# Reordered attention units, with row work moved off the boundary before the FFN

### What does this kernel compute?

```python
x = x + L0_attn(layernorm(x))   # causal, 16 heads of 16, x is 2 x 1024 x 256
x = x + L0_ffn(layernorm(x))    # ternary weights, silu(x W1) * (x W3), then W2, hidden 682
x = x + L1_attn(layernorm(x))   # rope, ALiBi, tanh cap, 32 heads, 8 groups
x = x + L1_ffn(layernorm(x))    # softmax-gated mix of 8 low-rank experts

# L0_attn
scores = einsum('bhqd,bhkd->bhqk', q, k) / sqrt(HD)
scores = where(tril(ones((s, s))), scores, -inf)
out = einsum('bhqk,bhkd->bhqd', softmax(scores), v)
return out.transpose(0, 2, 1, 3).reshape(b, s, d) @ wo.T
```

### What was edited?

- The units go in the order (0,0), (0,1), (1,0), (1,1), (2,0), (3,0), (2,1), (3,1), so that the first 512 rows are complete two units before the end. The DMA moves of quads 2 and 3 are issued earlier.
- The plan places the projection of pairs 0 and 1, their residual, and the normalisation of the first 512 rows (root, normalise, turn, low) among the work of the last two units.
- The last unit's output is copied out of PSUM and nothing more. Its turn and division, the projection of pairs 2 and 3 and their residual stand in the FFN's first three chunks; the second 512 rows are normalised after chunk 3 instead of before chunk 0.
- Banks come from the plan, with the reader that each use must wait for, in place of a fixed alternation: couples take the two freest of 4, 5, 6, and once the maxima are over, of 0 to 6.
- The filler matmuls at the attention's end are gone. `kl` and `out_sb` outlive the attention.

The diff, cut to its core; the signatures and the bookkeeping of the plan are left out:

```diff
+    bank_free, reader, taken = [0.0] * 7, [None] * 7, {}
...
+    def pick(choice):
+
+        return min((max(bank_free[b] for b in banks), banks) for banks in choice)
+
+    def score_banks():
+
+        if next_couple == 0:
+            return [(4, 5)]
+        spare = range(4) if next_max[0] > last_unit else ()
+        return [tuple(sorted([*spare, 4, 5, 6], key=lambda b: (bank_free[b], b))[:2])]
+
+    def take(entry, banks):
+
+        taken[entry] = (banks, tuple(reader[b] for b in banks))
...
+        if pairs and first_half in out_done:
+            what = ("turn_pair", pairs[0])
+            choices.append((max(pe, out_done[first_half], pick(homes(what))[0]), 1, *what))
...
+        if step:
+            ready = max(pe, step[0])
+            if step[1] == "turn_rows":
+                ready = max(ready, pick(homes(step[1:]))[0])
+            choices.append((ready, 0, step[1], 0))
...
-        if next_project == projections and (next_couple == 0 or next_mix == len(groups)) and start - pe > BUSY + HOP:
+        if next_project == projections and next_couple == 0 and start - pe > BUSY + HOP:
...
-    UNITS = [(quad, half) for quad in range(QUADS) for half in range(HALVES)]
+    UNITS = [(0, 0), (0, 1), (1, 0), (1, 1), (2, 0), (3, 0), (2, 1), (3, 1)]
...
-        slot = lambda n: psum[:, 2 * (n % 2):2 * (n % 2) + 2, :]
-        ring_bank = lambda step, n: psum[:, 4 + step % RING, 0:n]
+        banks_of = lambda *what: BANKS[what][0]
+
+        def slot(n):
+
+            at = banks_of(*ITEMS[n])
+            return psum[:, at[0]:at[-1] + 1:max(1, at[-1] - at[0]), :]
+
+        score_bank = lambda c, par, n: psum[:, banks_of("couple", c)[par], 0:n]
...
+                move_quad(2, Q)
                 for u in range(1, NU):
                     put_max(sp, u)
-                    if u < 5:
-                        move_quad(2 + (u - 1) // 2, (Q, K)[(u - 1) % 2])
+                    for quad, which in {1: [(2, K)], 2: [(3, Q), (3, K)]}.get(u, ()):
+                        move_quad(quad, which)
...
-                        if rest == ["out", LAST]:
-                            invert_rows(nc, dve, next_rows, 0)
-                            normalise_rows(nc, dve, next_rows, 0, next_xn)
-                            low_rows(nc, dve, next_rows, 0, LAST_NORM)
+                        {"max": take_max, "turn": turn_max, "out": take_out, "scale": take_scale}[rest[0]](n, *rest[1:])
+                    elif kind == "project_pair":
+                        add_pair(*rest)
+                    elif kind == "normalise":
+                        invert_rows(nc, dve, next_rows, 0)
+                        normalise_rows(nc, dve, next_rows, 0, next_xn)
+                    elif kind == "low":
+                        low_rows(nc, dve, next_rows, 0, row_banks())
...
-                            if u == LAST:
-                                root_rows(nc, act, next_rows, 0)
-                    elif kind == "item" and rest[0] == "pair":
-                        j = rest[1]
-                        act.wait_ge(filled, number["pair", j] + 1)
-                        if j >= 2:
-
-                            act.wait_ge(projected, j - 1)
-                        nc.scalar.activation(turned_sb[:, j % 2, :], slot(number["pair", j])[:, 0, :], ACT.Copy).then_inc(copied, 1)
-                high_rows(nc, act, next_rows, 0, LAST_NORM)
+                    elif kind == "turn_pair":
+                        j = rest[0]
+                        act.wait_ge(pairs_turned, j + 1)
+                        nc.scalar.activation(turned_sb[:, j % 2, :], pair_banks("turn_pair", j)[0], ACT.Copy).then_inc(copied, 1)
+                    elif kind == "root":
+                        root_rows(nc, act, next_rows, 0)
+                    elif kind == "turn_rows":
+
+                        for quad_moved in moved[3:5]:
+                            act.wait_ge(quad_moved, MOVES)
+                        high_rows(nc, act, next_rows, 0, row_banks())
...
+                def wait_banks(*what):
+
+                    for reader in BANKS[what][1]:
+                        if reader is None:
+                            continue
+                        by, nth = reader
+                        if by == "exp":
+                            pe.wait_ge(exps_done, nth + 1)
+                        elif by == "pair":
+                            pe.wait_ge(added, nth + 1)
+                        elif by == "low":
+                            pe.wait_ge(next_rows["low_ready"], 1)
+                        else:
+                            pe.wait_ge(free, nth + 1)
+
                 def item(n, kind, of, i=None):
                     bank = slot(n)
-                    if n >= 2:
-
-                        pe.wait_ge(free, n - 1)
+                    wait_banks(*ITEMS[n])
...
-                        if rest == ["pair", 3]:
-                            turn_rows(nc, pe, next_rows, 0, next_xn, ident, LAST_NORM)
...
+                def finish_context():
+
+                    dve.wait_ge(out_turned, 1)
+                    view = OUT_BANK.rearrange("p (b h d) -> p b h d", b=4, h=QUAD)
+                    nc.vector.reciprocal(recip[:, :, :], view[:, :, :, HD0]).then_inc(recip_done, 1)
+                    dve.wait_ge(recip_done, 1)
+                    to = context[:, :, QUAD * HD0 * LAST_QUAD:QUAD * HD0 * (LAST_QUAD + 1)]
+                    nc.vector.tensor_tensor(to.rearrange("p b (h d) -> p b h d", h=QUAD), view[:, :, :, 0:HD0],
+                                            recip[:, :, :].unsqueeze(3).broadcast_to([P, 4, QUAD, HD0]), ALU.mult)\
+                        .then_inc(context_done, 1)
+
+                def add_pair(j):
+
+                    first = TT // 2 + 2 * j
+                    dve.wait_ge(projected, j + 1)
+                    pair = x[:, first:first + 2, :]
+                    nc.vector.tensor_tensor(pair, PAIR_BANKS[j].rearrange("p (t d) -> p t d", t=2), pair, ALU.add)\
+                        .then_inc(rows_added, 1)
+                    dve.wait_ge(rows_added, j + 1)
+                    for t in range(first, first + 2):
+                        measure_rows(nc, dve, rows, t)
...
-                invert_rows(nc, dve, rows, 1)
-                normalise_rows(nc, dve, rows, 1, xn)
+                finish_context()
...
+                        if i == 0 and c in (1, 2):
+                            add_pair(c - 1)
+                        if i == 0 and c == SECOND_ROWS:
+                            invert_rows(nc, dve, rows, 1)
+                            normalise_rows(nc, dve, rows, 1, xn)
...
-                root_rows(nc, act, rows, 1)
...
+                        if n == 0:
+                            for j in range(2):
+                                act.wait_ge(pairs_turned, j + 1)
+                                nc.scalar.activation(turned_sb[:, j, :], PAIR_BANKS[j], ACT.Copy).then_inc(copied, 1)
+                        if n == SECOND_ROOT:
+                            root_rows(nc, act, rows, 1)
...
+                def turn_out():
+
+                    for b in range(4):
+                        last = nc.tensor.transpose(OUT_BANK[:, b * P:b * P + P], out_sb[:, 1, b * P:b * P + P], ident[:, :])
+                    last.then_inc(out_turned, 1)
+
+                def turn_pair(j):
+
+                    pe.wait_ge(context_done, 1)
+                    for t in range(2 * j, 2 * j + 2):
+                        for k in range(KC):
+                            at = DM * (t % 2) + k * P
+                            last = nc.tensor.transpose(PAIR_BANKS[j][:, at:at + P], context[:, t, k * P:k * P + P], ident[:, :])
+                    last.then_inc(pairs_turned, 1)
+
+                def project_pair(j):
+
+                    pe.wait_ge(copied, j + 1)
+                    for t in range(2):
+                        for k in range(KC):
+                            at = DM * t + k * P
+                            last = nc.tensor.matmul(PAIR_BANKS[j][:, DM * t:DM * t + DM], turned_sb[:, j, at:at + P],
+                                                    wo_sb[:, k, :], start=(k == 0), stop=(k == KC - 1))
+                    last.then_inc(projected, 1)
...
+                        if n == 0:
+                            turn_out()
                         up(i, c, 1)
+                        if n == 0:
+                            turn_pair(0)
+                            turn_pair(1)
+                        if n in (1, 2):
+                            project_pair(n - 1)
```

More of the change, by code:

```diff
@@ L160, in merge @@
     turns, outs = [], []
-    tail = [("pair", j) for j in range(4)]
+    pairs, step = [0, 1], None
     scales = [("scale", n) for n in range(3)]
-    to_project, what_slot = [], {}
+    to_project = []
     last_unit = len(units) - 1
+    first_half = max(u for u, (_, half) in enumerate(units) if half == 0)
     group_last = {last: g for g, (_, _, _, last) in enumerate(groups)}
@@ L176, in merge @@
```

(96 more changed lines are left out.)

77 lines of the change are left out of this document (48 added, 29 removed).

### Where does the old version spend its time?

The page is one execution under the profiler, slowest core; times in us unless marked ns, Lnnn a source line. Parts: engine busy times, 40 slices in busy tenths (PEclk is TensorE's granted clock), DMA queues, the critical chain, the costliest instruction groups (busy, mean ns, idle before and its releaser), DMA issues. The chain is left out here.

```text
span 418.6 us, 7004 instructions; the slowest of 8 cores (402.9 to 418.6 us)
## 1 busy us (share of the span) xinstructions
PE 383.6 (92%) x2642; PEld 238.9 (57%) x2642; DVE 290.2 (69%) x495; ACT 218.3 (52%) x369; POOL 130.3 (31%) x112
## 2 busy tenths in 40 slices
PE   9989898999999998989899899499899999999986
PEld 9754445435445353426788677366465565565575
DVE  2556867768787882212666778619999999997763
ACT  1321241476776767455357646376465555678421
POOL 0009994000000000000076202226574565577300
PEclk9998755599999999865999999889999999999999
DMA  7675220440440000000390036613634844631010
GB/s 160 191 205 123 52 45 1 74 81 3 78 78 3 4 2 4 0 2 0 78 395 34 2 86 145 171 40 83 148 80 100 245 97 116 151 90 44 25 52 25
DMA packets 21741, 34.62 MB, mean 83 GB/s; under 512 B 5128, under 2 KB 12296, under 8 KB 21580
## 3 DMA queue, kind: packets, MB, share of 16 engines
q1 hardware_dynamic: 20908, 33.38, 31.7%
q10 hardware_dynamic: 800, 0.80, 0.8%
HBM read 14.96 MB, written 0.72 MB: 37 GB/s over the span
## 5 line engine op out<-in xcount | busy, mean ns | idle before, releaser
L603 ACT ACTIVATE a_probs<-psum 128x512 f32<-128x512 f32 (+2 forms) x160 | 80.2, 555 | 57.6 <-PE psum L670 32.2
L496 DVE TENSOR_REDUCE a_part_max<-psum 128x2 f32<-128x1024 f32 (+2 forms) x80 | 86.4, 1114 | 18.5 <-PE psum L670 9.6
L1277 ACT ACTIVATE arena<-psum 128x896 f32<-128x896 f32 (+4 forms) x48 | 38.9, 810 | 47.4 <-PE psum L1546 46.8
L1243 POOL TENSOR_TENSOR arena<-arena,keep_sb 128x128 f32<-128x128 f32 x64 | 51.1, 816 | 30.6 <-ACT arena L1299 30.6
L1367 DVE TENSOR_TENSOR arena<-arena 128x896 f32<-128x896 f32 (+6 forms) x52 | 48.2, 927 | 3.5 <-PE psum L1567 1.2
L662 PE MATMUL psum<-a_q,a_k 50*128 50x512 f32 (+3 forms) x192 | 45.4, 483 | 5.7 <-ACT a_probs L603 5.3
L752 PE MATMUL psum<-a_probs,a_values 128*17 128x512 f32 (+3 forms) x384 | 47.7, 576 | 1.2 <-ACT a_out_sb L615 1.2
L662 PEld LDWEIGHTS psum<-a_q,a_k 50*128 50x128 f32 x192 | 20.5, 210 | 44.6 <-ACT a_probs L603 41.6
L1919 POOL CAST keys_hh<-arena 112x1024 fp32r<-112x1024 f32 x1 | 1.0, 1038 | 141.6 <-DMA arena<-key_aux 141.6
L662 PE MATMUL psum<-a_k,a_q 48*128 48x512 f32 (+3 forms) x192 | 42.9, 478 | 1.9 <-DVEq L515 0.8
L1545 PE MATMUL psum<-queries,keys_hh 128*128 128x512 f32 (+4 forms) x96 | 37.1, 391 | 6.6 <-DMA queries<-a_q_low 5.9
(11 more groups left out here) (191 smaller groups left out, 695.8 us busy)
## 6 DMA issues: line engine op xcount, KB each, us to landing
keys_hh<-a_k_high SPq DMA_DIRECT2D x26, 128.0 KB, 2.3
queries<-a_q_high SPq DMA_DIRECT2D x26, 128.0 KB, 2.4
a_raw<-w SPq DMA_DIRECT2D x3, 768.0 KB, 10.2
arena<-wq SPq DMA_DIRECT2D x1, 2048.0 KB, 11.8
a_wo<-wo SPq DMA_DIRECT2D x8, 256.0 KB, 3.9
queries<-a_q_low SPq DMA_DIRECT2D x13, 128.0 KB, 2.4
keys_la<-a_k_low SPq DMA_DIRECT2D x12, 128.0 KB, 2.4
rows<-x SPq DMA_DIRECT2D x4, 256.0 KB, 7.9
```

The costliest lines, as they stand in the source:

```text
L496: nc.vector.reduce_max(part_max[:, u % 2, s, :, pair:pair + per, qb], scores, AXIS.X).then_inc(free, 1)
L603: nc.scalar.activation(to[:, pair:pair + per, par, :], ring_bank(step, per * (512 - q0)).rearrange("k (b n) -> k b n", b=per), ACT.Exp, sc ...
L1243: nc.gpsimd.tensor_tensor(part, part, keep[:, :].unsqueeze(1).broadcast_to([P, REP, OB]), ALU.mult).then_inc(masks_done, 1)
L1277: nc.scalar.activation(to, scores, ACT.Tanh, scale=1.0 / (30.0 * HD1 ** 0.5)).then_inc(tanhs_done, 1)
```

### How fast was the old version?

| | us |
|---|---|
| median of 3 runs | 419.31 |
| the profiled execution, its own time | 420.37 |
| its span on the slowest core (core 3) | 418.6 |
| span of the fastest core (core 5) | 402.9 |
| TensorE busy on core 3 | 383.6 (92%) |
| VectorE busy | 290.2 (69%) |
| ScalarE busy | 218.3 (52%) |
| ScalarE exponentials of the first attention (L603) | 80.2 |
| VectorE row maxima of the first attention (L496) | 86.4 |

### Did it help?

The edit cost 2.6% of the run time.

The change makes the kernel slower: 426.91 us (median of 10 runs, 425.11 to 429.63) against 418.41 us before (10 runs beside them), ratio 1.0257 with the 95% interval 1.0189 to 1.0326. The ratio is taken over fast runs alone, without the executions in which one die (four of the cores) ran longer at a lower clock or the time lay over 1.5% above the kernel's fastest, so it is not the quotient of the two medians (1.0203).

The account below looks back on a forecast made before the run. The prediction took TensorE to bound the kernel where the change acts, with gaps and a lower clock at the attention's end. Boundary, last units and clock summed as 419.3 - 3.7 - 1.5 - 4.5 = 409.6 us, range 402 to 416 us.

Parts of the forecast that it names:

- The chain at the boundary: Between the attention's last output copy and the FFN's first matmul: 9.4 us removed, -3.7 us net of moved work.
- The FFN's growth: In the FFN: 4.2 us of moved TensorE work plus 1.5 us for ScalarE, 5.7 us in all.
- the moved TensorE work: Into the FFN: turns of pairs 2 and 3 (1.34 us), half the projections (1.8), last output's turn (about 1); 4.2 us charged.
- ScalarE's change of function: In the FFN: ScalarE must switch its function in the middle of the chunks, estimated at 1.5 us.
- The attention's row work: In the last two units: 2.9 us of row work fits into waits on exponentials, which seven banks shrink; net -1.5 us.
- The clock: At the attention's end: fewer waits keep TensorE denser, returning about half the slowest core's clock loss, -4.5 us.
- the 8.5 us that the forecast held core 3 to lose: Last 25 us (180 to 205 us): core 3 at clock 0.66 lost 0.34 x 25 = 8.5 us of full-speed time.
- Seven banks: Last scores, attention's end: seven PSUM banks instead of three shrink the 14.5 us of waits on exponentials; within the net -1.5 us.
- The strongest way to the other side: Row work delays exponentials, longer FFN start starves TensorE, low clock only moves: 421.5 us; slower had chance 0.05.

### Why was the prediction wrong?

The forecast was 409.6 us, faster by 9 us; the kernel took 426.9 us, slower by 8.5. The main cause: the 9.0 us that went at the boundary between attention and FFN came back almost whole in the FFN (+8.3 us), and the attention, which was to gain 6 us, grew by 8.8, chiefly because the new order of the units puts the last unit's maxima beside the long unit just ahead of it (+5.8 us in the last four units) and because TensorE's waits on PSUM banks were doubled (most of the +3.0 us in the first four). With the old order put back alone the kernel took 422.4 us, with the doubled waits made single alone 423.7 us, with the second 512 rows normalised one chunk earlier in the FFN alone 424.0 us.

- **The chain at the boundary was read rightly.** The forecast took 9.4 us between the last copy of the attention's output and the FFN's first matmul; 9.0 us of it went in the mean of the cores (from the start of the copy, 9.9 to 0.9 us).
- **The FFN's growth was undercounted: 5.7 us forecast, 8.3 measured.** For the moved TensorE work the forecast had 4.2 us and the trace has 4.3, which is luck, as the parts were wrong: it took the 16 projection records at the attention's end (3.62 us) for all four pairs of row tiles and moved half, when they were the last two pairs and all of them moved; set in the stream of the FFN's matmuls they cost 3.1 us. The term that was missed is the chain behind them. 1.5 us were set aside for ScalarE's change of function as a cost by itself. On core 3 TensorE waited 2.8 us for the normalised second rows, and the change of function was a link of that chain: ScalarE loaded its function again (1.28 us) before the gate, and VectorE waited 2.27 us for the gate ahead of the normalisation. On the other cores the clock fell besides, with 2.7 to 6.7 us at half speed in the FFN. With the normalisation one chunk earlier the wait was gone and six cores had no low clock, the FFN took 43.5 instead of 46.5 us, and the kernel 424.0.
- **The attention's row work was to gain 1.5 us net, as if the order of the units cost nothing.** This is the step that failed most: only the row work was looked at. The alternating order had a short unit (four key blocks) ahead of the last long one, so the last maxima (turned at 156.0 us in the mean) were done long before they were needed. With two long units at the end they are turned at 175.6 us, the last unit waits for the DMA of its maxima, and ScalarE stood idle for 3.4 to 3.8 us there on every core. The last four units took 68.9 instead of 63.1 us, and 63.2 us with the old order put back alone. With the row work held back until the maxima were done, in the new order, they took 66.4 us, and the kernel showed no gain (427.4 us, four runs). So most of the loss goes with the order and a part with the row work beside the maxima.
- **A cost not looked for at all: the waits.** Each use of a bank pair waits once for each bank's reader, though both mostly stand on one counter. Between the second and the fourth unit's output every core took 29.6 us instead of 29.1 with single waits (29.3 before), the first four units took 127.9 instead of 125.3 us in the mean, and the kernel 426.9 instead of 423.7 us. With the DMA moves put back beside the old order the kernel took 422.1 us, and 422.4 without, so the moves cost nothing that shows.
- **The clock was to give back 4.5 us and went the other way.** The forecast rested on denser TensorE work at the end. The half-clock time up to the last copy rose from 40.6 to 53.8 us in the mean of the cores; with the old order alone it was 44.4, and with old order, old moves and single waits together 34.2. What it costs can be estimated from cores of one profile. In the first four units of the changed kernel core 5 had 13.7 us at the half clock and took 120.9 us, core 0 had 51.2 and took 133.0: 0.32 us lost for each. In the last four units before, core 2 had none and took 59.4 us, core 3 had 16.9 and took 65.6: 0.37 for each. So the 8.5 us that the forecast held core 3 to lose at the attention's end were about 6.2. And with 6.4 and 6.8 us more at the half clock in the two stretches, about 2.0 + 2.5 = 4.5 us of the attention's 8.8 are the low clock, by this estimate, and the rest the waits and gaps themselves. The low clock followed the gaps in the last four units (with seven banks 12.4 to 17.9 us in the new order and 4.3 to 6.4 in the old one, each from one profile of each kernel), but no run varies the clock alone. The Trainium skill, on the page "TensorE: Matmul & The Clock Gate", section "What's actually happening", says that activity releases the throttle. The trace agrees in direction for the last unit: in three banks TensorE was busy 24.3 of 33 us at a mean clock of 0.59, with seven banks 17.2 of 20 us at 0.70. But the busy share of a stretch does not give the clock here: before, over 180 to 205 us, core 2 had 21.4 us busy and 1.00, core 3 had 21.8 and 0.66.
- **Seven banks were seen as a gain, and the size was missed.** The forecast had the gain inside the net 1.5 us. In the new order the last unit took 19.6 us, and with its scores kept to three banks 31.8 us, and the kernel 441.2 us in the faster half of six runs. This gain is inside the measured loss. It hangs on the order: with the old order and seven banks the last unit took 26.8 us, against 25.5 before.
- **The strongest way to the other side, 421.5 us, had the right signs**: a longer FFN start and the low clock. It had neither the order nor the waits, and slower was given 5 in 100. The terms it names make 419.3 - 9.4 + 7.1 + 1.5 = 418.5 us; for the other 3 us, gaps and low clock, it gave no working.

With old order and earlier rows together the kernel takes 418.5 us, the time before (ratio 1.0001). All three repairs at once, with the single wait, were not run.

### What carries over to other kernels?

When a chain is taken off a boundary, price every matmul that moves at the full rate of the stage that receives it, and look for the wait that the moved chain makes there: here 9.0 us came off and 8.3 went on. When a stage is a pipeline of unequal units, ask of a new order what stands between each unit's first pass and its second, above all for the last one; a short unit ahead of the last long one was worth 4.5 us of 427, part of it through the clock. And where waits are made from a table of readers, reduce them to one per counter.

### What did the runs show of the hardware?

- A second wait on a counter that is already waited for is not free. Between the second and the fourth unit's output, at the full clock, the changed kernel had 45 semaphore instructions on TensorE's queue and the one with single waits 11. The 34 more cost 29.60 - 29.08 = 0.52 us, 15 ns each. Up to the last copy there are 199 instead of 60, so the waits by themselves come to about 2.1 us (an estimate, 139 x 15 ns); the kernel's time fell by 3.2 us, with less time at the half clock too (45.7 us against 53.8 up to the last copy).
- PSUM banks for a producer of scores and a consumer of exponentials: three banks 31.8 us, seven 19.6 us for the same unit in the new order, part of it through the clock. With the old order seven banks brought no such gain (26.8 us).
- In this attention a microsecond at the half clock cost about a third of a microsecond: in one profile of the changed kernel the first four units took 120.9 us with 13.7 us of it at the half clock, and 133.0 us with 51.2.
- Two function loads amid the exponentials cost just their own length and that of the root between them. The timeline of core 5 after, ScalarE:

```profile
151.03 1.09 ACT L674 ACTIVATE a_probs<-psum 128x512 f32<-128x512 f32 x2 [0.28 <-PE psum L734]
152.13 1.28 ACT L79 ACT_TABLE_LOAD   x1
153.43 0.21 ACT L79 ACTIVATE std<-var_eps 128x4 f32<-128x4 f32 x1
153.65 1.28 ACT L674 ACT_TABLE_LOAD   x1
154.95 1.09 ACT L674 ACTIVATE a_probs<-psum 128x512 f32<-128x512 f32 x2
```

  From the end of one exponential to the start of the next, 2.83 us for two loads and the root. The Trainium skill, on the page "ScalarE: Activation LUTs", section "What ACT_TABLE_LOAD costs", gives 1283 ns for the load, which the trace bears out (1.28 us), and a drain of about 1380 ns more for each switch, which this trace does not show: the next activation starts 0.02 us after the load.
